# Placing a small three-stage tower among the last steps of a long TensorE pipeline

**Trace summary.** The page is one execution under the profiler, slowest core; times in us unless marked ns, Lnnn a source line. Parts: engine busy times, 40 slices in busy tenths (PEclk is TensorE's granted clock), DMA queues, the critical chain, the costliest instruction groups (busy, mean ns, idle before and its releaser), DMA issues.

```text
span 2886.2 us, 63934 instructions
## 1 busy us (share of the span) xinstructions
PE 2794.4 (97%) x19048; PEld 2779.6 (96%) x19048; DVE 2720.4 (94%) x2508; ACT 1892.0 (66%) x5570; POOL 535.6 (19%) x454
## 2 busy tenths in 40 slices
PE   1699999999999999999999999999999999999998
PEld 1699999999999999999999999999999999999996
DVE  3699999999999999999999999999999999999993
ACT  2566666766766666666666676666666666676662
POOL 2697666666620000000000000000000000000000
PEclk7799999999999999999999999999999999999998
DMA  4333333333333223233233233222322322322310
GB/s 125 101 87 78 80 82 80 80 81 81 80 75 74 69 71 74 69 71 75 67 71 77 65 70 76 67 70 74 70 69 72 71 70 71 73 70 71 80 41 4
DMA packets 234433, 211.64 MB, mean 73 GB/s; under 512 B 35252, under 2 KB 231860, under 8 KB 234149
## 3 DMA queue, kind: packets, MB, share of 16 engines
q1 hardware_dynamic: 220257, 201.94, 28.6%
q0 software_dynamic: 13056, 6.46, 1.3%
q10 hardware_dynamic: 944, 1.68, 0.2%
HBM read 140.47 MB, written 3.93 MB: 50 GB/s over the span
## 4 chain that ended last, share of the span: by engine, by line
PE 93%; DVE 2%; SPq 2%; issue 1%; DMA 1%; POOL 1%; ACT 0%; DVEq 0%; POOLq 0%; ACTq 0%
PE ps L611 56%; PE ps L618 33%; PE ps L630 3%; DVE xl L411 1%; DVE x L404 1%; SPq L302 1%; PE ps L660 1%; POOL w L268 1%; SPq L296 1%; SPq L309 1%; PE ps L668 0%; DMA rows<-in_table,idx 0%; DMA hr<-hr 0%; DMA e_rep<-in_w 0%; DVE yraw L418 0%
## 5 line engine op out<-in xcount | busy, mean ns | idle before, releaser
L611 PE MATMUL ps<-w,xh 125*128 125x400 f32 (+1 forms) x9088 | 1882.8, 349 | 74.3 <-ACT xh L475 49.9
L475 ACT ACTIVATE xh<-x 125x1024 fp32r<-125x1024 f32 (+2 forms) x1152 | 1207.6, 1048 | 723.9 <-PE ps L618 598.5
L611 PEld LDWEIGHTS ps<-w,xh 125*128 125x128 f32 (+1 forms) x9088 | 1587.4, 190 | 75.8 <-issue 50.3
L411 DVE TENSOR_TENSOR xl<-x,xh 125x1024 fp32r<-125x1024 f32 (+2 forms) x1152 | 1392.4, 1209 | 79.0 <-PE ps L618 39.0
L404 DVE TENSOR_TENSOR x<-hr,e_rep 125x1024 f32<-125x1024 f32 x1024 | 1249.5, 1220 | 35.5 <-DMA hr<-hr 35.5
L618 PEld LDWEIGHTS ps<-w,xl 125*128 125x128 f32 (+1 forms) x9088 | 1191.9, 192 | 14.7 <-DVE xl L411 14.7
L618 PE MATMUL ps<-w,xl 125*128 125x200 f32 (+1 forms) x9088 | 1187.1, 273 | 14.1 <-DVE xl L411 14.1
L512 ACT ACTIVATE ps<-ps,bias_sb 100x32 f32<-100x32 f32 x2032 | 504.9, 249 | 0.0
L512 ACT ACTIVATION_READ_ACCUMULATOR ps<-ps,bias_sb (+1 forms) x2032 | 402.2, 198 | 0.0
L246 POOL DMA_INDIRECT rows<-in_table,idx x160 | 287.9, 1800 | 70.0 <-issue 45.9
L492 ACT ACTIVATE yraw<-ps 128x400 f32<-128x400 f32 x192 | 97.0, 505 | 175.7 <-PE ps L618 175.7
(11 more groups left out here) (37 smaller groups left out, 64.9 us busy)
## 6 DMA issues: line engine op xcount, KB each, us to landing
e_near_far<-scratch_e SPq DMA_DIRECT2D x512, 120.0 KB
e_rep<-scratch_e SPq DMA_DIRECT2D x512, 120.0 KB
hr<-hr SPq DMA_DIRECT2D x512, 80.0 KB
hr<-hr SPq DMA_DIRECT2D x512, 45.0 KB
e_rep<-scratch_e SPq DMA_DIRECT2D x512, 5.0 KB
scratch_e<-rows POOLq DMA_DIRECT2D x217, 16.0 KB, 2.2
rows<-in_table,idx POOLq DMA_INDIRECT x160, 5.7
e_rep<-in_w SPq DMA_DIRECT2D x4, 400.0 KB, 5.0
```

Of the source, the lines that this page charges most:

```text
L411: nc.vector.tensor_tensor(xl[0:s.k, s.at % LBUF, 0:s.tiles, :], x[0:s.k, s.at % XBUF, 0:s.tiles, :], xh[0:s.k, s.at % HBUF, 0:s.tiles, :]. ...
L475: nc.scalar.activation(xh[0:s.k, s.at % HBUF, 0:s.tiles, :], x[0:s.k, s.at % XBUF, 0:s.tiles, :], ACT.Copy).then_inc(xh_ready, 1)
L611: nc.tensor.matmul(ps[:, acc_bank(s.layer, c), 0:2 * MAPS], xh[0:s.k, buf_h, a, c * P:(c + 1) * P], w[s.layer][0:s.k, t, :, :].rearrange(" ...
```

**Starting point.**

| what | us |
|---|---|
| median of three runs (lowest, highest) | 2880.75 (2880.22, 2888.18) |
| the profiled execution's own time | 2887.84 |
| its span | 2886.2 |
| TensorE matmuls busy in the span | 2794.4 (97%) |
| VectorE busy | 2720.4 (94%) |
| ScalarE busy | 1892.0 (66%) |
| one `high_part`, mean | 1.048 |
| one `low_part`, mean | 1.209 |
| one multiply of layers 1 and 2, mean | 1.220 |
| last tower (16 samples): its 32 first-stage matmuls | 4.45 |
| TensorE's idle time ahead of the last turn-over | 1.20 |

**Task.**

```python
e = stack([tbl_f[ids[:, f]] for f in range(40)], axis=1)          # 512 x 40 x 32
h = e
for i, (W, bias) in enumerate(params):                            # W: 200 x (H*40), H = 40, 100, 100
    x = einsum('bhd,bmd->bhmd', h, e).reshape(B, -1, D)
    y = relu(einsum('oi,bid->bod', W, x) + bias[None, :, None])
    if i != 2:
        h, direct = split(y, 2, axis=1)                           # 100 maps each
    else:
        direct = y
    outs.append(direct)
z = concatenate(outs, axis=1).sum(-1)                             # 512 x 400
h = concatenate([z, dense_ctx], axis=1)                           # 512 x 416
h = maximum(h @ W_top1 + b_top1, 0)                               # 512
h = maximum(h @ W_top2 + b_top2, 0)                               # 256
y = h @ W_top3                                                    # 1
```

**Change tried.** TensorE runs the three stages of the first tower before step 16, after step 16 and before step 17, and between steps 18 and 19. In the first stage each of four output tiles is now finished before the next is begun. ScalarE does the relus of the stages after the high parts of steps 18 and 19, and the output copy after that of step 20; before, all of these stood after the high part of step 16. VectorE does the low parts of steps 14 and 15 before the multiply of step 16. Of the last tower, the products of two output tiles with the first two input tiles now stand ahead of the last turn-over.

```diff
--- before.py
+++ after.py
@@ -113,6 +113,8 @@
 
 HEAD = [s for i in (-2, -1, 0, 1) for s in turn_steps(i)]
 TAIL = [s for i in (62, 63) for s in turn_steps(i)]
+
+LAST = len(TAIL) - N1
 LOOP_FROM, LOOPS = 2, 30
 
 
@@ -455,7 +457,15 @@
                     add_halves(HEAD[p - LAG - 3])
             with dve.Fori(0, LOOPS) as k:
                 run(turn_steps(LOOP_FROM - 1, k), turn_steps(LOOP_FROM, k) + turn_steps(LOOP_FROM + 1, k))
-            run(turn_steps(61), TAIL)
+            run(turn_steps(61), TAIL[:LAST])
+            for s in TAIL[LAST - LAG:LAST]:
+                low_part(s)
+            for p in range(LAST, len(TAIL)):
+                multiply(TAIL[p])
+                if p >= LAST + LAG:
+                    low_part(TAIL[p - LAG])
+                if TAIL[p - LAG - 3].last:
+                    add_halves(TAIL[p - LAG - 3])
             for s in TAIL[-LAG:]:
                 low_part(s)
             add_halves(TAIL[-1])
@@ -585,9 +595,11 @@
                 if p < len(tail):
                     high_part(tail[p])
                 between(tail, p)
-                if p == TURN + 2 * N1:
+                if p == TURN + LAST + 2:
                     hidden_top1(0, 0, EARLY)
+                elif p == TURN + LAST + 3:
                     hidden_top2(0, 0, EARLY)
+                elif p == TURN + LAST + 4:
                     output(0, 0, EARLY)
             take_half(TAIL[-1])
             for part in range(2):
@@ -651,16 +663,15 @@
             with pe.Fori(0, LOOPS) as k:
                 run(turn_steps(LOOP_FROM - 1, k), turn_steps(LOOP_FROM, k) + turn_steps(LOOP_FROM + 1, k))
 
-            def tower(n, lo, hi):
-                for cs in (range(0, 2), range(2, ZC)):
-                    if n == 1 and cs[0] == 2:
-                        pe.wait_ge(z_last, 2)
-                    for m in range(H1T):
-                        for c in cs:
-                            last = nc.tensor.matmul(ps[:, m, lo:hi], wt1_sb[:, c, m * P:(m + 1) * P],
-                                                    z[0:ZROWS, c, lo:hi], start=(c == 0), stop=(c == ZC - 1))
-                        if cs[-1] == ZC - 1:
-                            last.then_inc(g1_sum, 1)
+            def top1(ms, cs, n, lo, hi):
+                for m in ms:
+                    for c in cs:
+                        last = nc.tensor.matmul(ps[:, m, lo:hi], wt1_sb[:, c, m * P:(m + 1) * P],
+                                                z[0:ZROWS, c, lo:hi], start=(c == 0), stop=(c == ZC - 1))
+                    if cs[-1] == ZC - 1:
+                        last.then_inc(g1_sum, 1)
+
+            def top2(n, lo, hi):
                 for m in range(H2T):
                     for k in range(H1T):
                         if m == 0:
@@ -668,24 +679,37 @@
                         last = nc.tensor.matmul(ps[:, m, lo:hi], wt2_sb[:, k, m * P:(m + 1) * P],
                                                 g1[k][:, lo:hi], start=(k == 0), stop=(k == H1T - 1))
                     last.then_inc(g2_sum, 1)
+
+            def top3(n, lo, hi):
                 for k in range(H2T):
                     pe.wait_ge(g2_ready, n * H2T + k + 1)
                     last = nc.tensor.matmul(ps[0:1, H1T - 1, lo:hi], wt3_sb[:, k:k + 1], g2[k][:, lo:hi],
                                             start=(k == 0), stop=(k == H2T - 1))
                 last.then_inc(out_sum, 1)
 
+
             tail = turn_steps(61) + TAIL
             for p in range(TURN, len(tail)):
-                if p == TURN + 2 * N1:
+                if p == TURN + LAST:
                     pe.wait_ge(top_loaded, 16 * TOP_LOADS)
                     pe.wait_ge(y_read, 189)
                     pe.wait_ge(y_summed[1], UNITS)
-                    tower(0, 0, EARLY)
+                    top1(range(H1T), range(ZC), 0, 0, EARLY)
+                elif p == TURN + LAST + 1:
+                    top2(0, 0, EARLY)
+                elif p == TURN + LAST + 3:
+                    top3(0, 0, EARLY)
                 contract(tail[p])
                 if tail[p - 2].last:
                     turn_over(tail[p - 2])
+            pe.wait_ge(y_read, 190)
+            top1(range(2), range(2), 1, EARLY, BATCH)
             turn_over(TAIL[-1])
-            tower(1, EARLY, BATCH)
+            top1(range(2, H1T), range(2), 1, EARLY, BATCH)
+            pe.wait_ge(z_last, 2)
+            top1(range(H1T), range(2, ZC), 1, EARLY, BATCH)
+            top2(1, EARLY, BATCH)
+            top3(1, EARLY, BATCH)
 
 
 # ---- launch: one core; numpy lays data out only ----
```

**Effect.** The kernel needs nearly the same time, 0.49% less.

The changed kernel takes 2869.9 us (median of six runs, 2868.49 to 2875.4); six runs of the kernel before, the three of the table above and three taken beside the change, have the median 2887.46. The ratio of the means (2871.36 to 2885.51 us) is 0.9951, with a 95% interval of 0.9935 to 0.9967: 14 us faster, with room from 9.5 to 19. The medians alone lie 17.6 us apart. The profiled executions have spans of 2886.2 and 2873.7 us, 12.5 us apart.

The account below looks back on a forecast made before the run. TensorE, 97% busy, was taken to bound the kernel. The 12.8 us idle or at slow clock plus 0.7 us from the last tower, 13.5 us off 2880.75, gave 2867.3 us, between 2862.5 and 2873.5.

Parts of the forecast that it names:

- The first hole: At steps 14 and 15: low parts stand behind step 16's multiply, which awaits the hr load; TensorE waits 2.43 us, then runs slowly.
- The second hole: After the tower: TensorE waits 5.62 us for step 15's sums; the next high matmuls take 3.04 us instead of about 1.6.
- step 21 being the tightest: Its high part stands behind the output copy; low part done near 2852.8, wanted by TensorE at 2854.6, so no wait.
- 12.8 us foreseen: Steps 14 to 23: 58.5 us, of which 45.7 are work; the 12.8 us idle or at slow clock all come back.
- the split of the last tower: In the last tower 8 of 32 short matmuls (4.45 us in all) move into an idle 1.20 us; about 0.7 us back.
- The way to end slower: ScalarE's in-order relus starve steps behind each stage: three 5.6 us holes, about 3 us slow clock each; 2893 us; slower 0.02.

**Why the prediction was right, and where a term was off.**

**The main cause.** The kernel got faster because two holes of TensorE in its last 75 us closed, with the slow steps behind them 12.7 us in all, and both were made by the order of work in the queues of other engines. Steps are counted in the list of the last 24: 14 and 15 end the unit before the last, 16 to 23 are layer 2 of the last one. From the start of step 14 to the end of step 23 the kernel before takes 58.54 us and the changed one 45.80; the spans differ by 12.5 us and the mean times by 14 (9.5 to 19). With the two edits of VectorE's and ScalarE's order and nothing else, the stretch took 45.79 us and the kernel 0.9954 (0.9937 to 0.9971) of the time before.

**The first hole.** The prediction said that the low parts of steps 14 and 15 stood behind a multiply that waits for a DMA, and that moving them ahead frees TensorE. That held. In the kernel before VectorE idles for 7.18 us at that multiply, and TensorE waits 2.43 us and then does the rest of steps 14 and 15 in 5.06 us in place of 3.23. With VectorE's order changed alone, wait and slow clock there were gone; the stretch took 53.49 us.

**The second hole.** The prediction said that ScalarE, holding the relus of the tower ahead of the high parts of steps 17 and 18, kept VectorE from the add that step 16 needs. That held too, and it is the larger part: 5.61 us of wait and 3.0 us of slow clock. ScalarE's own copy of half of step 15's sums stood behind the same relus; it was done at 2849.87, ahead of the low parts, which ended at 2851.54 and so set the end of the wait. With ScalarE's order changed alone, the stretch took 50.03 us and the kernel 8.4 us less (ratio 0.9971, 0.9961 to 0.9981).

**What the spreading of the stages does.** The prediction reckoned with the changed order of the stages and found no wait in it, step 21 being the tightest with 1.8 us to spare; the trace has 2.1 us. But it did not say that the spreading is needless, which it was. With both orders changed and the tower left whole, the stretch took 45.79 us. All of the gain is in the two queues of VectorE and ScalarE, none in TensorE's.

**Holes and clock.** The prediction took the holes from the difference of the stretch and the work in it, and so got the clock's part with them: 12.8 us foreseen, 12.74 measured, of which 8.0 are wait (2.43 + 5.61) and the rest steps at the slower clock. The rows show it: the granted clock is 0.66 behind the first wait and 0.50 behind the second, and 1.00 throughout after the change. The Trainium skill says in "TensorE: Matmul & The Clock Gate", Part 1, that the gate follows how busy the engine was of late and passes half or all of the pulses. The rows agree in that the slow steps came behind the two holes and went with them, and that whole stretches stand at 0.50 or 1.00; 0.66 is the mean of a stretch with a change in it.

**The term that was off.** The prediction gave 0.7 us to the split of the last tower (a part of its first stage moved ahead of the last turn-over), since 8 of its 32 short matmuls move into an idle 1.20 us and the final sums then set the start of the rest. The sums do set it: TensorE waits 0.58 us for them. What failed is the size. 4.45 us for 32 is a mean over both clocks, by which the first 16 would take 2.2 us; in the kernel before they took 1.7 (2875.98 to 2877.68), at the full clock, and the last 16 2.7. So the last 16 had already started 3.37 us after step 23, and with the split they start at 3.22: 0.15 us sooner. The prediction also left out that the clock falls to half in the midst of that tower, 2.8 to 4.3 us after step 23 in six traces, where each us sooner costs about 0.9. In the profiles the end, from step 23 on, became longer, 12.3 us for 11.9, as the clock fell at 3.6 us and not at 4.3. With the last tower's split made alone, that end took 11.9 us, no shorter than before. At equal fall the split form saves about 0.3 us, an estimate from one trace of each kernel. What sets the moment of the fall stays open. The Trainium skill, in "TensorE: Matmul & The Clock Gate", Part 1, states that the gate's window runs free and that the same kernel meets it at different points in different runs; the scatter of the falls is consistent with that, though with one trace of each kernel it is not shown.

**The way to end slower**, relus that starve the steps behind each stage and open three holes, did not come: the only trace of a stage in the step behind it is 0.2 us after the third, with the tower whole as with the stages spread.

**The number.** 2867.3 us was worked from 2880.75 us, the median of three executions, two of which were among the short ones. With three more the kernel before stands at 2887.46, and with twenty others at 2881.96. Taken from 2887.46 the same 13.5 us would have given 2874.0 us, where 2869.9 was measured; so that the forecast time came within 3 us is in part luck. The difference is the better test: 13.5 us was forecast and 14 (9.5 to 19) measured by the mean times, 12.5 by the spans.

**What to carry to other kernels.**

Where the busiest engine has a hole, look in the queues of the engines that feed it for an instruction that waits, and ask what behind it was already able to run: here two low parts stood behind a DMA wait, and two high parts behind a set of relus. Put what waits behind what does not, and count how many steps are then ready while it waits; three ready steps (7 us) covered all that followed, and interleaving the waiting work itself brought nothing more. Price a hole by the stretch around it minus the work in it: here the slow clock behind a hole cost between 40 and 75 per cent of the hole on top (2.3 and 3.0 us behind 5.6, 1.8 behind 2.4). Do not price a few short instructions by the mean of a row that spans both clocks.

**What the hardware showed that was not expected.**

The granted clock fell from 2.4 to 1.2 GHz in the last tower while TensorE was working. With both orders changed and the tower whole, the windows show it (columns as above):

```profile
2853.60:2856.40 2.80, 1.60 (x16) 1.59 (x15) 0.98 (x3) 1.34 (x3) 0.00 (x0) 1.00 0.03 6
2856.40:2866.90 10.50, 8.46 (x43) 8.17 (x42) 0.38 (x2) 1.82 (x7) 0.00 (x0) 0.50 0.00 0
```

Before the fall TensorE had been fully busy up to 2853.6, then idle for 1.20 us, then at work again on four transposes and matmuls of 16 columns. In the changed kernel the 16 short matmuls behind z took 3.29 us, 0.21 each, almost all at half clock; the 16 ahead of them took 0.12 each at the full one. In the kernel before, a wait of 5.6 us ahead of the last unit and one of only 2.4 us were each followed by slow steps, so the short one cost three quarters more than its length (2.43 us of wait, 1.8 of clock).
